# Reordering the fourth iteration of a software-pipelined SSM convolution and mixture kernel

### What is the reference?

```python
K = 2.0 * jnp.einsum('hn,hnl->hl', Cs, jnp.exp(P)).real
y = jnp.fft.irfft(u_f * k_f, n=n)[..., :Lq]
y = y + u_m * D[:, None]
y = y * mask[:, None, :]
# y: (64 batches, 64 heads, 1024) -> rows of length 1024
scores = xf @ Wr.T                       # 1024 -> 64
gates = softmax(top_k(scores, 16))
h = jnp.einsum('nd,krd->nkr', xf, A)     # 1024 -> 64 * 16
out = jnp.einsum('nkr,kdr->nd', h * G[:, :, None], B)
x = x + out * 2.0
```

### What does the change do?

In the fourth iteration alone, each of four engines takes its work in another order. On TensorE the kernel row of tile 5 comes between the high and the low products of the second half of down, and not after both. On VectorE `low_in` comes right after `low_out`, `low_x` ahead of `turn_squares`, and `add_skip`, `add_rows` and `scale_of` ahead of the powers of tile 6. On ScalarE `high_in` comes right after `high_out`, and `copy_k` between the sines and the decays. On SyncE the block of tile 5 is loaded after the squares are sent and before they are brought back, and the four stores of the turned weights come ahead of the iteration. No operation is added or taken out. (In the code the condition `second` names this fourth iteration.)

```diff
--- before.py
+++ after.py
@@ -337,11 +337,13 @@
                     source = bass.AP(moved_in.tensor, jm * (HT * P // JM), [[HT * P, QUAD], [QUAD * HT * P, JM], [1, HT * P // JM]])
                     sp.dma_start(square_in[jm * QUAD:(jm + 1) * QUAD, :].rearrange("r (q f) -> r q f", q=JM), source).then_inc(s_inback, 16)
 
-            def move_squares(t):
+            def send_squares(t):
 
 
                 sp.wait_ge(s_squares, t + 1 - LAGGED)
                 sp.dma_start(moved, square_sb[:, :]).then_inc(s_away, 16)
+
+            def bring_squares(t):
                 sp.wait_ge(s_away, 16 * (t + 1 - LAGGED))
                 for jm in range(JM):
                     source = bass.AP(moved.tensor, jm * (ER // JM), [[ER, QUAD], [QUAD * ER, JM], [1, ER // JM]])
@@ -353,10 +355,16 @@
                     if summed(t + 2):
                         send_row(t + 2)
                 if conv:
-                    move_squares(t)
+                    send_squares(t)
+
+                second = isinstance(t, int) and t == LAGGED
+                if second:
+                    load_near(t + 2)
+                if conv:
+                    bring_squares(t)
                 if table:
                     send_powers(t + 3)
-                if prep:
+                if prep and not second:
                     load_near(t + 2)
                 if table:
                     if summed(t + 2):
@@ -378,11 +386,11 @@
 
             for i in range(HT):
                 sp.dma_start(row_at[i:i + 1, 0:PAD], k_sb[0:1, i, 0:PAD]).then_inc(s_ksent, 16)
-            step(LAGGED)
             sp.wait_ge(s_wsquares, 1)
             for q in range(JM):
                 sp.dma_start(bass.AP(weights_at.tensor, q * QUAD, [[P, QUAD], [QUAD * P, H // QUAD], [1, QUAD]]),
                              weights_sq[q * QUAD:(q + 1) * QUAD, :].rearrange("a (m x) -> a m x", x=QUAD)).then_inc(s_waway, 16)
+            step(LAGGED)
             sp.wait_ge(s_waway, JM * 16)
 
             sp.wait_ge(s_ksent, HT * 16)
@@ -634,22 +642,23 @@
                 if conv:
                     high_near(t + 1)
                     high_z(t + 1)
+                second = isinstance(t, int) and t == LAGGED
                 if prep:
                     high_out(t + 2)
+                if second:
+                    high_in(t + 2)
                 if conv:
                     for i in range(HT):
                         high_y(t + 1, i)
                 if prep:
                     high_x(t + 2)
-                    if isinstance(t, int) and t == LAGGED:
-                        high_in(t + 2)
-                    else:
+                    if not second:
                         high_moved_in(t + 2)
                 if table:
                     sines(t + 3)
+                    if second:
+                        copy_k(t + 2)
                     decays(t + 3)
-                if prep and not summed(t + 2):
-                    copy_k(t + 2)
                 if table and not last_table:
                     theta(t + 4)
 
@@ -1205,32 +1214,37 @@
                         mask_y(t + 1, i)
                 if prep:
                     low_out(t + 2)
-                    if summed(t + 2):
+                    if second:
+
+                        low_in(t + 2)
+                    else:
                         sum_rows(t + 2)
                 if table:
                     arguments(t + 3)
+                if second:
+                    low_x(t + 2)
                 if conv:
                     if not second:
                         dve.wait_ge(s_glo, 2 * t)
                     turn_squares(t)
                     for i in range(HT):
                         low_y(t + 1, i)
-                if prep:
+                if second:
+                    add_skip(t + 2)
+                    add_rows(t - 1, 1)
+                    scale_of(t)
+                elif prep:
                     low_x(t + 2)
-                    if second:
-                        low_in(t + 2)
-                    else:
-                        low_moved_in(t + 2)
+                    low_moved_in(t + 2)
                 if not second:
                     add_rows(t - 1, 0)
                 if table:
                     make_powers(t + 3)
                     turn_powers(t + 3)
-                if prep and not summed(t + 2):
-                    add_skip(t + 2)
-                add_rows(t - 1, 1)
-                if conv:
-                    scale_of(t)
+                if not second:
+                    add_rows(t - 1, 1)
+                    if conv:
+                        scale_of(t)
 
             def last_step(t):
                 gate(t)
@@ -1511,8 +1525,10 @@
 
                     pe.wait_ge(s_hg, 3 * t + 3)
                     turn_in(t + 2)
-                    down(t - 1, 1)
+                    pe.wait_ge(s_o, 2 * (t - 2) + 2)
+                    down_high(1, range(NE), first=True)
                     kernel_row(t + 2)
+                    down_low(1)
                 if not conv:
                     for n, blocks in enumerate(((7, 6, 5, 4), (3, 2, 1, 0))):
                         pe.wait_ge(s_hg, 3 * t + 2 + n)
```

### Where does the old version spend its time?

The page is one execution under the profiler, slowest core; times in us unless marked ns, Lnnn a source line. Parts: engine busy times, 40 slices in busy tenths (PEclk is TensorE's granted clock), DMA queues, the critical chain, the costliest instruction groups (busy, mean ns, idle before and its releaser), DMA issues.

```text
span 896.2 us, 15781 instructions
## 1 busy us (share of the span) xinstructions
PE 881.1 (98%) x4488; PEld 782.7 (87%) x4488; DVE 755.4 (84%) x2606; ACT 373.8 (42%) x629; POOL 7.6 (1%) x25
## 2 busy tenths in 40 slices
PE   6999999999999999999999999999999999999998
PEld 4667998998899998899998889998889999889997
DVE  7899998888898888898888888888889888888722
ACT  5763554444443354443344443344444344432100
POOL 3000000000000000000000000000000000000000
PEclk9999999999999999999999999999999999999999
DMA  7631315443334453334443434444343445333331
GB/s 235 240 59 48 77 30 142 119 138 112 113 105 117 122 136 117 112 106 110 139 119 117 116 115 104 134 117 121 116 120 112 117 117 134 112 112 116 95 95 48
DMA packets 74759, 103.32 MB, mean 115 GB/s; under 512 B 23972, under 2 KB 56804, under 8 KB 74740
## 3 DMA queue, kind: packets, MB, share of 16 engines
q1 hardware_dynamic: 74212, 102.63, 40.1%
q0 software_dynamic: 160, 0.10, 0.2%
q10 hardware_dynamic: 368, 0.36, 0.1%
HBM read 67.34 MB, written 34.93 MB: 114 GB/s over the span
## 4 chain that ended last, share of the span: by engine, by line
PE 91%; DVE 5%; ACT 1%; issue 1%; DMA 1%; POOL 1%; ACTq 0%; DVEq 0%; POOLq 0%
PE out_ps L1367 25%; PE h_ps L1367 18%; PE out_ps L1371 12%; PE h_ps L1371 9%; PE turn_ps L1367 8%; PE turn_ps L1371 4%; PE conv_ps L1323 2%; PE conv_ps L1324 2%; PE conv_ps L1325 2%; PE conv_ps L1296 1%; PE conv_ps L1333 1%; PE conv_ps L1297 1%; PE conv_ps L1334 1%; PE conv_ps L1335 1%; PE conv_ps L1298 1%; PE h_ps L1376 1%
## 5 line engine op out<-in xcount | busy, mean ns | idle before, releaser
L1367 PE MATMUL out_ps<-b_lo,g_hi 128*128 128x512 f32 x496 | 196.2, 395 | 0.0
L1367 PE MATMUL out_ps<-b_hi,g_hi 128*128 128x512 f32 x496 | 194.7, 393 | 0.0
L1367 PE MATMUL h_ps<-a_hi,y_hi 128*128 128x384 f32 x480 | 161.4, 336 | 0.0
L1367 PE MATMUL h_ps<-a_lo,y_hi 128*128 128x384 f32 x480 | 161.3, 336 | 0.0
L1371 PE MATMUL out_ps<-b_hi,g_lo 128*128 128x512 f32 x496 | 122.7, 389 | 0.3 <-DVE g_lo L1047 0.3
L1367 PEld LDWEIGHTS out_ps<-b_lo,g_hi 128*128 128x128 f32 x496 | 93.2, 188 | 21.2
L1371 PEld LDWEIGHTS out_ps<-b_hi,g_lo 128*128 128x128 f32 x496 | 93.0, 188 | 20.8 <-DVE g_lo L1047 0.8
L1367 PEld LDWEIGHTS out_ps<-b_hi,g_hi 128*128 128x128 f32 x496 | 93.0, 188 | 20.0 <-ACT g_hi L561 0.6
L827 DVE SCALAR_TENSOR_TENSOR z<-swapped,step_other,part 128x64 f32<-128x64 f32 x384 | 92.4, 282 | 12.2 <-DVE swapped L822 0.3
L820 DVE SCALAR_TENSOR_TENSOR part<-z,step_own,conv_ps 128x64 f32<-128x64 f32 x384 | 90.5, 277 | 9.7 <-POOL step_other L439 1.3
L1371 PE MATMUL h_ps<-a_hi,y_lo 128*128 128x384 f32 x480 | 93.1, 336 | 0.0
(11 more groups left out here) (234 smaller groups left out, 1482.5 us busy)
## 6 DMA issues: line engine op xcount, KB each, us to landing
xt_in<-in_xt SPq DMA_DIRECT2D x32, 512.0 KB, 3.3
x_in<-in_x SPq DMA_DIRECT2D x62, 256.0 KB, 3.7
out<-x_in SPq DMA_DIRECT2D x62, 256.0 KB, 3.1
moved<-square_sb SPq DMA_DIRECT2D x28, 512.0 KB, 2.7
square_sb<-moved SPq DMA_DIRECT2D x112, 128.0 KB, 2.9
b_in<-in_b_t SPq DMA_DIRECT2D x8, 512.0 KB, 6.5
a_in<-in_a_t SPq DMA_DIRECT2D x8, 512.0 KB, 9.1
moved_in<-square_in SPq DMA_DIRECT2D x26, 128.0 KB, 2.8
```

The source lines that it names most:

```text
L1367: pe.matmul(o, hi[:, c, :], moving[:, c, columns], start=first and c == order[0] and moving is w_hi, stop=False)
```

### What were the times without the change?

| | |
|---|---|
| median of 3 | 897.99 us (897.95 to 898.41) |
| the profiled execution | 897.98 us, its span 896.2 us |
| TensorE matmul (PE) busy | 881.1 us, 98% |
| VectorE (DVE) busy | 755.4 us, 84% |
| ScalarE (ACT) busy | 373.8 us, 42% |
| granted TensorE clock | 1.0 |

### What did the forecast say?

TensorE was taken to bound the kernel, busy 881.1 of 896.2 us. The terms 0.7 + 0.1 gave 0.8 us less, up to 1.1 if the second wait shrinks: 897.1 us, range 896.5 to 897.8.

### Faster or slower?

About level: a run takes 0.14% less time than it did.

The kernel takes 896.65 us (median of 22, 896.39 to 896.96) against 897.88 us for the kernel before (median of 22, 897.65 to 898.41): 1.23 us less, a ratio of 0.9986 with the interval 0.998 to 0.9992, or 0.7 to 1.8 us. The profiled execution has a span of 894.7 us against 896.2 us.

What follows compares the result with a forecast made beforehand.

Steps and rivals of the forecast that it cites:

- TensorE bounds the kernel: Whole kernel: TensorE busy 881.1 of 896.2 us; its two fourth-iteration waits, 1.0 us together, are nearly all that can be saved.
- the first wait: TensorE ahead of tile 5's feed, for in_lo: 0.7 us goes, plus about 0.1 for the first matmul after a gap.
- the second wait: TensorE ahead of tile 5's near product, for t_lo: 0.3 us, of which about 0.3 stays; up to 1.1 total if shrinking.
- the two waits form a race: At tile 5's near product: TensorE arrives near 148.8, t_lo is done near 149.1, so about 0.3 us of waiting stays.
- moving the row's two products changes no work: TensorE, second half of down: placing the row's two products between high and low products changes no work.
- The danger: Block's gather holds squares beyond 148, gates and t_lo follow; tile 5's near product waits 2 us more, about 899.2 us.
- the squares' later return: Squares turned 1.8 us later, return issued behind the block's load, landing near 144 instead of 141.9; some 3 us slack remain.

### Why the prediction held in its time, and where its reasons were wrong

The main cause of the measured 1.23 us: TensorE's near product of tile 5 starts 1.45 us sooner, because both things that it waits for come sooner, TensorE's own arrival and VectorE's t_lo, and because the turned weights' stores, moved ahead, keep a new wait of the next iteration away. TensorE comes sooner by the feed's operands (in_lo right behind o_lo, xt_lo ahead of the squares' transpose), t_lo mainly by VectorE's tail (skip, row sum and reciprocal ahead of the powers, with the kernel row made and copied early). Taking one away shows what it carries, in the stretch from the near product of tile 4 to the feed of tile 6, which the whole change shortens by 1.46 us. Without the new order of VectorE's tail (the feed's operands first and the stores ahead, nothing else) it shrank by only 0.23 us. With everything but the stores' place it grew by 0.76 us, and the kernel took 899.91 us, 1.7 us more than before. With VectorE's tail alone in its new order it shrank by 0.55 us; the tail together with the stores ahead was not tried.

The forecast of 897.1 us and its range held in part by luck. It was 0.45 us too high because one term was too small, and it counted nothing for the stores, without whose new place the same work on the other engines makes the kernel slower than before.

- **That TensorE bounds the kernel and that its waits in the fourth iteration are what can be saved: right.** Both waits (0.71 us for in_lo, 0.32 us for t_lo) are gone from its list, and from tile 6's feed to the end the kernel takes 732.3 us as before.
- **0.7 us plus 0.1 us for the first wait: slightly low.** In_lo now starts at 131.27 (131.4 was reckoned), and the up product behind the feed starts 0.99 us sooner, counted from the near product of tile 4. With the wait of 0.71 us goes the gap's after-effect: the six matmuls of the feed and the step to the up product took 1.33 us before and 1.20 after, and the step into the feed another 0.15 us.
- **That the second wait keeps 0.3 us: this term was mis-sized.** The prediction put z's first copy at 138.9 and t_lo's end near 149.1. Measured are 138.44 and 148.39. Skip and row sum ran at 136.22 and 136.29, right behind y_lo, and powers started at 137.34 without waiting; and from the copy to t_lo's start it took 9.52 us, not 9.79, as a wait of 0.25 us in the chain of z went too. So 0.46 us came off (1.45 less 0.99), where none was in the sum. TensorE's own steps say the same. Where it did not wait, the near product started 1.39 to 1.42 us after the last group of eight up products (125.49 and 126.91 for tile 4, before). For tile 5 that group starts at 148.13 before and at 147.11 after, so TensorE was ready near 149.53 and near 148.51, an estimate from these steps. The product started almost 0.5 us behind that before, of which the list calls 0.32 a wait, and within 0.02 us of it after. The sum was 0.8 us, up to 1.1; the trace has 1.45 to 1.5 and the medians 1.23.
- **That the two waits form a race: right, and stronger than written.** The near product starts 0.13 to 0.14 us behind t_lo's end in the kernel before (149.86, 150.00), in the whole change (148.39, 148.52), with the feed's operands alone (149.46, 149.60) and with the kernel row put after the low products (149.73, 149.87). In these kernels VectorE sets it, in the whole change only just, as TensorE is ready at about 148.5 there too. With VectorE's tail alone it is the other way round: t_lo ended at 149.80 and the product started at 150.93, when TensorE came. So the feed's own part, 1.0 us of TensorE's waiting, is worth 0.44 us there by itself (0.24 us with the stores ahead), the tail 0.34 us, and both together 1.45 us.
- **That moving the row's two products changes no work: true, but it is not idle either.** With the row after the low products the near product of tile 5 came 0.86 us later. ScalarE makes the copy of the row in front of the decays, and powers waited 0.79 us for them. The order on VectorE pays only if the row comes early.
- **The danger: sought in the wrong transfer.** The prediction watched the squares' later return, behind the load of tile 5's block. They came back 1.8 us later (g_hi started at 143.70, near 144 was written), which harmed nothing. (They were sent 1.47 us later, at 135.15 instead of 133.68, where 1.8 us had been reckoned for the turn.) The stores of the turned weights, which the change also moves, had no term in the sum. With SyncE as before and all else changed, SyncE read the weights back at 154.62 instead of 152.69, VectorE waited 2.86 us in front of tile 6's row sum, TensorE waited 1.21 us for in_lo of tile 6, and a further 0.9 us was lost after it (733.23 against 732.35 us to the end); the kernel took 898.97 us against 896.65 with the whole change. In the kernel before VectorE came to the row sum at 156.23 with no wait shown, 3.5 us after the read of 152.69, and such reads took 3.1 us to land in the median (2.2 to 4.8): some 0.4 us of slack, an estimate from these figures. Any change that starts VectorE sooner or lets SyncE run later uses it up.

The Trainium skill, DMA: Bandwidth & Descriptors, section Rules for kernel authors, advises to "Issue the DMA early, do compute, wait on its semaphore late". The traces here agree: stored at 116.70 instead of 148.96, the weights are read back without a wait on their stores, and the wait of 2.86 to 3.57 us that VectorE had in the three kernels with the feed's operands first and the stores behind does not occur. The same section wants a wait on the first transfer's semaphore before a transfer that reads what it wrote; the kernel does so, and in the order of before that wait lies between the last store's issue and the read at 152.69, in SyncE's own row of transfers, where it holds up all that come behind it.

### What carries over to other kernels?

Where two chains meet in one operation, a wait of one engine is not worth its own length: find when the other chain arrives, and move both. And follow a reordering one iteration further than the waits it removes. Where an engine issues transfers in program order and waits for each, a delay of one reaches those behind it: here the squares were sent 1.6 us later, and the weights were read 1.9 us later. The transfer with the least slack may belong to something that the change seems to have nothing to do with. Transfers whose data have long been ready are worth trying further ahead.

### What was not expected?

- The four stores of the turned weights, 8 KB each, decide more than any computation of the change: 899.91 us with them behind the iteration, 896.65 us with them ahead, though TensorE, VectorE and ScalarE run the same instructions in the same order.
- A wait costs more than it shows. With SyncE as before and all else changed, TensorE waited 1.21 us ahead of tile 6's feed, and the remainder of the kernel was longer by 0.88 us as well (733.23 against 732.35 us). All of that lies in one iteration: 13.73 against 13.04 us from that feed to the near product of tile 6, where the list has 0.41 us as a wait for t_lo, and 13.87 against 13.65 us on to the feed of tile 7.
- The whole change leaves some 0.2 us of the same kind. From the near product of tile 5 to the feed of tile 6 it took 13.85 us before and 13.84 after, but 13.64 us with VectorE's tail alone, the one kernel where that product did not stand for t_lo.
- The start of the span is not steady: the near product of tile 4 begins between 126.88 and 128.18 us in programs that are alike up to there. Differences below 1 us were readable in stretches of the trace and not in every total. In the program that began latest (VectorE's tail alone) the granted clock was 0.50 from 18 to 20 us, behind a wait of 1.7 us on TensorE, and 1.00 in the kernel before; in those that began 0.4 to 0.5 us late it was 1.00 in all of the first 128 us, and what moved their start stays open.
- ScalarE's table loads between sines and decays take 1.28 us each, and the next operation follows within 0.02 us (from the load at 133.19 to the sines at 134.48, before; the operation ahead of the load ends at 133.17). The Trainium skill, ScalarE: Activation LUTs, section What ACT_TABLE_LOAD costs, gives about 1283 ns for the load, and the trace agrees; the drain of about 1380 ns that it adds to each switch is not to be seen in this trace, and the measured 1.28 us decides here.
